# The recurrence of a two-layer kernel: each head in a PSUM bank of its own

## The diff under test

1. diag, pair, level, cross128, cross256 and cross512 fill two banks: head 0 "mix", head 1 `HB` = "s1", the bank of the odd row-max products. The order of the matmuls is token tile first, then head, then half, and there is no fence in these steps (wkvsum keeps its own).
2. cross512 is one step instead of two.
3. DVE and ACT take each head's half out of its bank by an instruction of its own: 2 of 128x256 in place of 1 of 128x512 for diag, pair and level; 2 of half the size for cross128 and cross256; 2 for cross512 as before.
4. `WARM_NORM` is 0.
5. `DRIFT`, `MOVED` and `SHIFTED` have new values for nearly every step on every engine. With the new tables most instructions stand within three places of where they stood.
6. `home(step)` replaces `MISC[layer]` and gives the same bank; waits for a step that has two banks are made on both.

```
-WARM_START, WARM_MIX, WARM_LEVEL, WARM_NORM = 5, 0, 0, 1
+WARM_START, WARM_MIX, WARM_LEVEL, WARM_NORM = 5, 0, 0, 0
...
-    mix += [(0, "cross128"), (0, "cross256"), (0, "cross512", 0), (0, "cross512", 1), (0, "wkvsum"), (0, "wkv"), (0, "wkvT"), (0, "finish")]
+    mix += [(0, "cross128"), (0, "cross256"), (0, "cross512"), None, (0, "wkvsum"), (0, "wkv"), (0, "wkvT"), (0, "finish")]
...
+HB = SB[1]
...
+SPLIT = ("diag", "pair", "level", "cross128", "cross256", "cross512")
+def home(step):
+    return MISC[step[1]]
+def sides(step):
+    return home(step), HB
-DRIFT = 0.0000
+DRIFT = 0.000478
...
+    if kind in SPLIT:
+        return list(sides(step))
+    return [home(step)] * (2 if kind in ("mixin", "decay") else 1)
...
-FENCED = [s for s in PLAN if s[2] in ("diag", "pair", "level", "cross128", "cross256", "wkvsum")]
+FENCED = [s for s in PLAN if s[2] == "wkvsum"]
...
+            def halves(s):
+                return [room(s, b) for b in sides(s)]
...
-                    for h in range(NH0):
-                        for q in range(NT):
-                            ch, o = slice(HS * h, HS * h + HS), (q * NH0 + h) * HS
+                    ps = halves(s)
+                    for q in range(NT):
+                        for h in range(NH0):
+                            ch, o = slice(HS * h, HS * h + HS), q * HS
                             for half in range(2):
                                 tok = slice(q * P + HS * half, q * P + HS * half + HS)
-                                last = mm(ps[HS * half:HS * half + HS, o:o + HS], a[ch, tok], b[ch, tok], start=True, stop=True)
-                        if h == 0:
-                            fence(s, last)
-                    last.then_inc(filled[misc], 1)
+                                last = mm(ps[h][HS * half:HS * half + HS, o:o + HS], a[ch, tok], b[ch, tok], start=True, stop=True)
+                            if q == NT - 1:
+                                last.then_inc(filled[sides(s)[h]], 1)
...
+                    runs = {"cross128": NT, "cross256": 2, "cross512": 2}[kind]
+                    for r in range(runs):
+                        for h in range(NH0):
+                            ch, o = slice(HS * h, HS * h + HS), slice(T // 2 // runs * r, T // 2 // runs * (r + 1))
+                            if kind == "cross128":
+                                last = mm(ps[h][0:HS, o], a[ch, r * P:r * P + HS], a[ch, r * P + HS:(r + 1) * P], start=True, stop=True)
+                            elif kind == "cross256":
+                                last = mm(ps[h][:, o], a[ch, 2 * r * P:(2 * r + 1) * P], a[ch, (2 * r + 1) * P:(2 * r + 2) * P], start=True, stop=True)
+                            else:
+                                last = mm(ps[h][:, r * 2 * P:(r + 1) * 2 * P], a[ch, r * P:(r + 1) * P], a[ch, 2 * P:4 * P], start=True, stop=True)
...
                 elif kind == "cross512":
-                    A(p512[:, which[0]], content(s, misc)[:].rearrange("p (c n) -> p c n", c=2), ACT.Copy).then_inc(emptied[misc], 1)
+                    for h, b in enumerate(sides(s)):
+                        A(p512[:, h], content(s, b)[:].rearrange("p (c n) -> p c n", c=2), ACT.Copy).then_inc(emptied[b], 1)
...
-                    ps = content(s, misc)[:].rearrange("p (m c) -> p m c", c=HS)
-                    mask = masks_sb[:, i:i + 1, :].to_broadcast([P, NT * NH0, HS])
+                    mask = masks_sb[:, i:i + 1, :].to_broadcast([P, NT, HS])
+                    for h, b in enumerate(sides(s)):
+                        ps = content(s, b)[:, 0:T // 2].rearrange("p (q c) -> p q c", c=HS)
...
+                            v.copy_predicated(pdiag[:, :, h, :], mask.bitcast(I32), ps).then_inc(emptied[b], 1)
```

More of the change, by code:

```diff
@@ L358 @@
     "pe": {
-        (0, "combine"): (1.13, 0, 0), (0, "cross128"): (-0.08, 0, 0), (0, "cross256"): (-0.05, 0, 0), (0, "cross512"): (0.07, 0, 0),
-        (0, "decays"): (-2.27, 0, 0), (0, "diag"): (-0.82, 0, 0), (0, "fetch"): (0.26, 0, 0), (0, "finish"): (-0.29, 0, 0),
-        (0, "gate"): (-0.13, 0, 0), (0, "gather"): (0.77, 0, 0), (0, "load"): (0.68, 0, 0), (0, "norm"): (-2.34, 0, 0), (0, "normT"): (0.03, 0, 0),
-        (0, "normx"): (5.29, 0, 0), (0, "pair"): (-0.1, 0, 0), (0, "place"): (-1.4, 0, 0), (0, "rank"): (0.34, 0, 0), (0, "scatter"): (0.01, 0, 0),
@@ new lines @@
+        (0, "fetch"): (-2.2023, 0, 0), (0, "finish"): (0.841, 0, 0), (0, "gate"): (-2.4013, 0, 0), (0, "gather"): (-2.2615, 0, 0),
+        (0, "keep"): (6.322, 0, 0), (0, "level"): (0.32, 0, 0), (0, "load"): (0.1123, 0, 0), (0, "mixin"): (0.0247, 0, 0),
+        (0, "norm"): (3.263, 0, 0), (0, "normT"): (-0.0863, 0, 0), (0, "normx"): (6.3606, 0, 0), (0, "pair"): (0.0103, 0, 0),
+        (0, "place"): (-0.7738, 0, 0), (0, "proj"): (0.1139, 0, 0), (0, "rank"): (0.2827, 0, 0), (0, "route"): (-0.0077, 0, 0),
@@ L369 @@
+        (1, "soft"): (0.0004, 0, 0), (1, "stack"): (-0.0133, 0, -0.1724), (1, "up"): (0, -0.0349, -0.0558), (1, "weigh"): (1.5271, 0, 0),
+        (1, "weights"): (8.1735, 0, 0), (1, "xT"): (-0.475, 0, 0), (1, "yout"): (4.8397, 0, 0),
     },
     "act": {
-        (0, "cross256"): (1.28, 0, 0), (0, "cross512"): (-0.36, 0, 0), (0, "diag"): (0.12, 0, 0), (0, "down"): (0.02, 0, 0),
-        (0, "fetch"): (8.85, 0, 0), (0, "finish"): (-2.91, 0, 0), (0, "gate"): (6.21, 0, 0), (0, "gather"): (0.42, 0, 0), (0, "keep"): (-0.23, 0, 0),
@@ new lines @@
+        (0, "decay"): (0.1992, 0, 0), (0, "decays"): (-0.0568, 0, 0), (0, "diag"): (-0.4055, 0, 0), (0, "down"): (0.0198, 0, 0),
+        (0, "fetch"): (19.1053, 0, 0), (0, "finish"): (-2.4763, 0, 0), (0, "gate"): (1.9313, 0, 0), (0, "gather"): (-0.2004, 0, 0),
+        (0, "keep"): (-1.2706, 0, 0), (0, "level"): (2.39, 0, 0), (0, "load"): (4.1786, 0, 0), (0, "lora"): (-18.1581, 0, 0),
+        (0, "mixin"): (2.8073, 0, 0), (0, "norm"): (-5.7704, 0, 0), (0, "normT"): (-0.4849, 0, 0), (0, "normx"): (4.0334, 0, 0),
@@ L395 @@
+        (1, "weights"): (-5.2492, 0, 0), (1, "xT"): (-3.4966, 0, 0), (1, "yout"): (4.3456, 0, 0),
     },
     "pool": {
-        (0, "combine"): (-0.53, 0, 0), (0, "cross128"): (-0.84, 0, 0), (0, "cross256"): (0.07, 0, 0), (0, "cross512"): (0.16, 0, 0),
-        (0, "decays"): (-0.06, -1.3, 0), (0, "diag"): (9.38, 0, 0), (0, "down"): (-0.16, 0, 0), (0, "fetch"): (-1.95, 0, 0),
-        (0, "finish"): (4.4, 0, 0), (0, "gate"): (-5.92, 0, 0), (0, "keep"): (3.33, 0, 0), (0, "level"): (1.82, 0, 0), (0, "load"): (2.7, 0, 0),
@@ new lines @@
+        (0, "fetch"): (-15.1721, 0, 0), (0, "finish"): (2.0399, 0, 0), (0, "gate"): (-7.7334, 0, 0), (0, "gather"): (-0.9832, 0, 0),
+        (0, "keep"): (7.7251, 0, 0), (0, "level"): (-8.7224, 0, 0), (0, "load"): (8.0773, 0, 0), (0, "lora"): (-0.1005, 0, 0),
+        (0, "mixin"): (-4.8304, 0, 0), (0, "norm"): (0.3895, 0, 0), (0, "normT"): (-2.834, 0, 0), (0, "normx"): (-3.8682, 0, 0),
+        (0, "pair"): (-1.0836, 0, 0), (0, "place"): (-17.4744, 0, 0), (0, "proj"): (-0.9473, 0, 0), (0, "rank"): (-6.9123, 0, 0),
@@ L411 @@
+        (1, "scatter"): (-6.7346, 0, -0.1418), (1, "smax"): (-0.4033, 0, 0), (1, "soft"): (0.8115, 0, 0), (1, "stack"): (9.1417, 0, 0),
+        (1, "up"): (-5.9065, 0, 0), (1, "weigh"): (-0.2258, 0, 0), (1, "weights"): (-5.1633, 0, 0), (1, "xT"): (3.0479, 0, 0),
+        (1, "yout"): (-2.546, 0, 0),
     },
     "sp": {
[L413 to L414 removed]
@@ L996, in step @@
+                    pe.wait_ge(emptied[HB], fill((n, 0, "cross512"), HB))
                     ps = room(s, misc)
```

430 lines of the change are left out of this document (233 added, 197 removed).

## The computation

```
xn = layernorm(x)
x  = x + recurrence(xn) * silu(moe_0(xn))      # layer 0
xn = layernorm(x)
x  = x + attention(xn)  * silu(moe_1(xn))      # layer 1, 16 heads of 8 channels
```

```
y_t = r_t S + (r_t . u k_t) v_t
S   = exp(-exp(w_t)) S + k_t v_t^T             # decay per channel
```

## Where the time went without the edit

| | |
|---|---|
| median of 3 runs | 2515.82 us (2512.67 to 2520.53) |
| the profiled execution | 2512.7 us, its span 2510.7 us |
| PE busy | 2243.5 us, 89% of the span |
| DVE, ACT, POOL busy | 1623.3, 1395.2, 1247.4 us |
| one sequence in the middle | 141.87 us, PE busy in 133.99 of it |
| granted TensorE clock, mean | 0.953 |

### Profiler output for the unedited kernel

One profiled execution on the slowest core, in us unless ns is written; L12 is line 12 of the kernel. 1 busy time (PEld: TensorE's weight loads), 2 busy tenths in 40 slices (PEclk: granted clock), 3 DMA queues, 4 the chain that ended last, 5 costly groups with the idle time before them and its releaser, 6 DMA issues. The chain is left out here.

```text
span 2510.7 us, 51608 instructions
## 1 busy us (share of the span) xinstructions
PE 2243.5 (89%) x16986; PEld 1596.2 (64%) x16986; DVE 1623.3 (65%) x4284; ACT 1395.2 (56%) x3013; POOL 1247.4 (50%) x1364
## 2 busy tenths in 40 slices
PE   2576899999999999999999999999998999998795
PEld 1463567676676767676676767667675767665463
DVE  2436475776768586676758686676858676666562
ACT  0222556556665656556665656566665656665463
POOL 3144626454743746454843746445753647324603
PEclk5776999999999999999999999999999999999896
DMA  3330232424333332423333333333333233321152
GB/s 105 111 99 11 63 102 78 132 84 126 108 113 93 116 113 88 126 88 121 113 104 95 112 101 105 111 92 111 114 116 108 86 118 104 112 83 46 37 148 64
DMA packets 308775, 248.34 MB, mean 99 GB/s; under 512 B 31040, under 2 KB 300064, under 8 KB 308512
## 3 DMA queue, kind: packets, MB, share of 16 engines
q1 hardware_dynamic: 292128, 211.46, 28.2%
q0 software_dynamic: 16384, 33.59, 4.4%
HBM read 195.77 MB, written 48.10 MB: 97 GB/s over the span
## 5 line engine op out<-in xcount | busy, mean ns | idle before, releaser
L1610 DVE TENSOR_REDUCE rowmax<-bank_s 128x1 f32<-128x512 f32 x1024 | 690.0, 684 | 275.5 <-PE bank_s L1053 271.9
L1228 ACT ACTIVATE probs<-bank_st 128x512 f32<-128x512 f32 x992 | 591.2, 596 | 329.4 <-PE bank_st L1068 318.5
L1068 PE MATMUL bank_st<-qs,ks 128*128 128x512 f32 x992 | 459.7, 463 | 38.9 <-ACT probs L1228 38.4
L1053 PE MATMUL bank_s<-ks,qs 128*128 128x512 f32 x1024 | 461.6, 462 | 12.3 <-DVE rowmax L1610 7.1
L904 PEld LDWEIGHTS bank_e<-xT_sb,wbuf 128*128 128x128 f32 x2944 | 383.3, 193 | 60.1 <-issue 37.9
L904 PE MATMUL bank_e<-xT_sb,wbuf 128*128 128x128 f32 x2944 | 397.9, 279 | 11.0 <-ACT y_sb L1163 7.1
L1372 POOL DMA_INDIRECT yg<-ys_d,index x256 | 251.7, 983 | 199.7 <-issue 160.9
L1495 DVE SCALAR_TENSOR_TENSOR hid<-hid,bank_e 128x256 f32<-128x256 f32 x432 | 179.4, 415 | 232.3 <-ACT hid L1149 231.3
L1068 PEld LDWEIGHTS bank_st<-qs,ks 128*128 128x128 f32 x992 | 189.7, 191 | 169.9 <-ACT probs L1228 101.1
L1053 PEld LDWEIGHTS bank_s<-ks,qs 128*128 128x128 f32 x1024 | 196.1, 193 | 102.1 <-issue 47.0
L1082 PE MATMUL bank_pv<-probs,v 128*32 128x512 f32 x2048 | 254.2, 615 | 1.4 <-ACT probs L1228 1.4
(11 more groups left out here) (239 smaller groups left out, 3487.2 us busy)
## 6 DMA issues: line engine op xcount, KB each, us to landing
wbuf<-up SPq DMA_DIRECT2D x368, 128.0 KB
wbuf<-gate SPq DMA_DIRECT2D x368, 128.0 KB
wbuf<-down SPq DMA_DIRECT2D x368, 128.0 KB
xs_sb<-xs_d SPq DMA_DIRECT2D x80, 256.0 KB
ys_d<-y_sb SPq DMA_DIRECT2D x80, 256.0 KB, 2.8
xn<-x SPq DMA_DIRECT2D x16, 256.0 KB, 3.5
x<-x SPq DMA_DIRECT2D x16, 256.0 KB, 3.9
yg<-ys_d,index POOLq DMA_INDIRECT x256
```

Of the source, the lines that this page charges most:

```text
L1053: mm(room(s, b)[:], qs[:, slot, q * P:(q + 1) * P], ks[:, slot, j, :], start=True, stop=True).then_inc(filled[b], 1)
L1068: mm(room(s, b)[:], ks[:, slot, j, k * P:(k + 1) * P], qs[:, slot, :], start=True, stop=True).then_inc(filled[b], 1)
L1228: A(probs[:, tile % PRING, :], ps[:], ACT.Exp).then_inc(emptied[b], 1)
L1610: v.reduce_max(rowmax[:, h // HG % 2, NT * (h % HG) + q:NT * (h % HG) + q + 1], content(s, b)[:], AX).then_inc(emptied[b], 1)
```

## Timing with the edit

Change in run time: -5.1%.

The changed kernel takes 2382.2 us (median of four runs, 2382.0 to 2387.6) against 2514.4 us of the kernel before beside it: a ratio of 0.9486, 95% interval 0.9464 to 0.9507. The forecast was 2400 us. The profiled execution of the changed kernel has a span of 2385.8 us.

The account below looks back on a forecast made before the run. PE's own stream of work was taken to bound the kernel. 124 us (matmuls) and 10 (ones) made 134, less 5 for s1 and a tenth for waits: 116 us, so 2400 us; range 2380 to 2470, the forecast's own 2380 to 2425.

Parts of the forecast that it names:

- main mechanism: In the ten steps on PE, both heads' row halves run abreast once the stop goes: 7.8 us a sequence, 124 in all.
- 124 less a tenth: The ten steps' 124 us gain on PE, less a tenth for waits where PE arrives earlier than its operands.
- The matmuls: Diag, pair, levels and cross steps on PE: 41 us without row halves abreast, 124 with them; the upper was taken.
- 32 records without a stop take 1.09: A level on PE: 1.36 us with its stop, 1.09 without, so the stop costs 0.27 a step, the gain's lower bound.
- The moves: New places of instructions on all engines: costed at nothing, covered by PE's open 7.9 us a sequence, 0.3% either way otherwise.
- The second bank: Head 1 in s1: shortages of 0.7 us a sequence, less 0.4 from parted softs, a net cost of 5 us.
- Both hide in 43 and 56 us of open time: Added DVE and ACT copy instructions cost nothing in a sequence's open time; uncovered they would cost 23 us in all.
- The products of ones: One before normT's transposes in each sequence: removal gains 0.41 to 0.87 us, middle 0.64, times 16: 10 us.
- Rival 1: On PE the row halves take turns and only the stops' waits go: 2470 us; chance 0.13.
- rival 2: PE starts no more than one record per 0.03 us, so 64-column steps lose only their stops: 2450 us; chance 0.10.
- Rival 3: POOL and ACT set the levels' pace because factors don't move forward with PE: 2464 us; chance 0.06.
- Rival 4: DVE empties s1 late, so PE waits at the next odd smax: slower, 2575 us at four steps of ten; chance 0.05.

Follow-up runs that it names:

- e5: The kernel before with only the new tables of places, cross512's one entry used for both its halves: 2482.8 us, ratio 0.9881.
- e10: The changed kernel with head 0's matmuls before head 1's, a PE wait between them in all ten steps, and the product of ones back: 2494.5 us, ratio 0.9945.
- e3: The changed kernel with head 0's matmuls before head 1's and a PE wait for head 0's products between them in all ten steps: 2491.7 us, ratio 0.9920.
- e2: The changed kernel with all matmuls of head 0 before those of head 1, without a stop between: 2404.2 us, ratio 0.9569.
- e8: The kernel before without its products of ones (WARM_NORM = 0), nothing else changed: 2508.7 us, ratio 0.9999.
- e14: The changed kernel with 14 more VectorE copies a sequence, from SBUF, behind the masked copies: 2447.1 us, ratio 0.9736.
- e12: The changed kernel with two token tiles of each head in turn in diag, pair and levels, without a wait: 2386.1 us, ratio 0.9502.

## Looking back

### Why the prediction was right, and where it wasn't

The forecast of 2400 us and its main mechanism held: 116 us were forecast, 132 measured. Of the points that it named, the level's elapsed time (0.61 forecast, 0.63), cross512 (1.1, 1.06), a sequence (134 to 135, 134.1), PE's share of it (over 92%, 95%) and the waits of bank_s on the row maxima (no more than 10 us on top; 9.3 after 7.1) came as written. The path from one kernel to the other, run by run, shows which terms were right (steps between two groups of runs are uncertain by some us: +12 and -3 are +16 and -6 by the ratios):

```
before                                2511.8
new places alone (e5)                 2482.8   -29    forecast 0
second bank, halved copies (e10)      2494.5   +12    forecast +5
no product of ones (e3)               2491.7    -3    forecast -10
no stop, heads in turn (e2)           2404.2   -87.5  \ forecast -112
heads alternated (changed kernel)     2382.2   -22    / (124 less a tenth)
```

**The matmuls: right in sum, wrong in its parts.** 109.5 us were measured, and the table of steps (14.44 - 6.90 = 7.54 us a sequence, 121 us) shows that nine tenths of what left PE's stream left the span, the share that the forecast took. But it put 41 us on the stop and 83 on the alternating order, by the step "32 records without a stop take 1.09". That step took for granted that the program's order is the order of starts. Without a stop PE runs ahead by itself, the stop was worth 87.5 us, and the order 22.

**The moves: the step that failed most.** "I cost them at nothing; their cover is the 7.9 us that are open on PE." An open microsecond on the engine that bounds the kernel isn't cover, it is what a better order can win: e5 won 29 us, 1.8 us a sequence. Somewhat over half of it was idle time, in two lines of the waits above all; the rest went, by estimate, with the pieces at half the clock that came with these waits. The larger of the two lines stood in the earlier trace rows (probs, 38.4 us), and the forecast spoke of the new places parting the softs, and gave it 0.4 us a sequence inside another term. The clock of 0.98 it saw in the earlier trace rows and took for full; there was time in it too. That the sum came out within 16 us is in part luck: the moves gave 29 us that it had at nothing, and the second bank and the products of ones together took back about 14 of them.

**The second bank: too small.** +12 in place of +5. The forecast's own account of it (level 1 directly behind an odd smax in every second sequence) makes 5.2 of the 9.0 us in the new line of the waits: six waits of 0.87 us in twelve sequences. "Both hide in 43 and 56 us of open time" isn't safe for VectorE: additions of 94 and 134 us beside the levels cost 0.43 to 0.48 of each us. The change itself adds about 15 us of VectorE's work; no run took the halved copies alone, so that their share of the 12 us stays open.

**The products of ones: right in size for the new order only.** 10 forecast, 11 measured there (9 by the ratios); but 1 and 3 us in the two other places where one was removed, differences that are hardly clear of the noise. The forecast's 0.64 us was a middle between its ends, and the trace of e8 bears it out for that place in PE's stream: 9.8 us / 16 = 0.61, 0.86 in one sequence and 0.30 in the next. What failed to arrive came behind it; the clock, which the forecast put at nothing, is a candidate.

**The rivals.** Rival 1 (the stop alone) and rival 2 (the rate of starts) fall by the rows: two row halves abreast, a level in 0.63 us. Rival 3 (factors come late): PE's waits of the ten steps for POOL are 4 us in the whole run, as before. Rival 4 (the shared bank stops PE): the waits of the ten steps on the row maxima and of either side on the masked copies add up to some 20 us, a third of the bound of 60 that was set for it; e14 shows that it is near, though: 134 us more on VectorE would have given back half of the gain.

### What to carry to other kernels

Where a stop stands between two groups of small matmuls because they share a PSUM bank, give each row half its own bank first; the order of the matmuls matters far less than the stop. Price a reorder by the open time of the engine that bounds the kernel and by its own largest waits, not at nothing. Look at the granted clock beside the waits: a long wait can cost more than its idle time. An engine that is busy two thirds of the time isn't free: before adding work to it, ask which bank it holds longer, and what is queued behind it that the bounding engine waits for.

### What the runs showed of the hardware

- *Four quarters of the array run abreast, at 0.016 us between starts.* In the changed kernel's level, the first of 32 records starts at 1215.94 us and the 31st at 1216.41. The Trainium skill, "TensorE: Matmul & The Clock Gate", section "Wait — 56ns, not 53.3ns?", has a floor of about 25 ns between starts; here it doesn't hold for records that go to different quarters.
- *PE starts matmuls of the other row half ahead of earlier ones in the program*, in a level by six records (e2: ten of sixteen alone, then mixed; e12: two of eight), in a cross step by three (e2), so that blocks of eight (e12) cost 0.05 us a level against strict alternation and blocks of sixteen 0.28. The Trainium skill, "TensorE: Matmul & The Clock Gate", section "The mechanism", says that matmuls start and end in the program's order; the starts recorded in e2 don't agree. Nor do those of cross512 there, where the heads alternate; it takes 1.07 us in turn, 2.23 with a stop. Ends are modelled in the profile, so nothing is said of them here.
- *A stop of PE on its own product* costs 0.13 us by itself (e3: 0.74 less 0.61), and 0.45 us a level with the overlap that it forbids (1.36 less 0.91).
- *Long waits of PE went with pieces at half the clock.* In the kernel before, each of the four waits of 3.5 us for kT that lie between 450 and 2150 us goes with 3 to 7 us at 1.2 GHz; in e14 six of the eight waits of 1.9 to 2.5 us do. In the changed kernel the longest wait there is 1.5 us and the granted clock 1.00. Two of the pieces in the kernel before follow waits of 1.1 to 1.2 us, so that the length of a wait alone doesn't tell it.
